# A decoder layer's token tiles: eight of one sequence each become seven flat ones of 128 rows, and the maxima of two heads are taken one head at a time

## What was changed

1. Tokens lie flat: `X` is 128 partitions by 7 tiles instead of 112 by 8, with tile `j` holding tokens 128j to 128j + 127. Layer norms, the broadcast of the first attention's rows (one matmul pair for each tile, its 128 columns of `sel` taken across sequences), the output projection, the transposes `x1` and `t2` and the splits behind them go by seven tiles. The mask `eye` that sums rows for each sequence now marks, in each tile, which rows belong to which sequence. For the queries, whose halves are 448 tokens, `PIECES` cuts tile 3 in two. A tile's output projection waits for the last sequence with a row in it. The copies of `X` to `acc` are 7 transfers of whole tiles instead of 15 pieces.
2. The last steps are dealt anew: there are seven `o` and seven `t2`, `t2` of tile 5 is in the last step and only `t2` of tile 6 comes behind the steps. From step 26 on, `turn(n, 2)` comes ahead of the step's first dense unit instead of behind it.
3. The maxima of heads 0 and 1 are taken one head at a time (two reductions for each head), those of heads 2 and 3 still together; the exponentials of a head wait for that head's own maxima (of 2, 4, 6 and 6 reductions).
4. ScalarE copies keys of the step's first dense unit out of PSUM behind the exponentials of head 0, where it copied them ahead of these.
5. `QSTEP`, the step of the second half's query sums, is 8 instead of 9; `t_parts` is cut in two (`t_parts`, `t_rests`), and its second part moves behind the steps.

```diff
@@ -69,19 +69,30 @@
 UNITS += [(f"k{c}", 1) for c in range(C)] + [("q", 0, c) for c in range(C)]
 UNITS += [("v0", 1), ("s", 1), ("qs", 0)] + [("q", 1, c) for c in range(C)] + [("v1", 1), ("v2", 1)]
-QSTEP = 9
-BIAS_STEPS = (2, 6, 10, 11, 14, 15, 18, 19)
+QSTEP = 8
+BIAS_STEPS = (2, 6, 10, 11, 14, 15, 18)
 STEPS = [((u, b), (v, b)) for b in range(2, B - 1) for u, v in (("k0", "k1"), ("v0", "k2"), ("v1", "k3"), ("v2", "s"))]
 STEPS += [((u, B - 1), (v, B - 1)) for u, v in (("k0", "k1"), ("k2", "k3"), ("v0", "s"), ("v1", "v2"))]
-STEPS += [(None, ("o", 0)), (None, ("o", 1))] + [(("t2", b - 2), ("o", b)) for b in range(2, 7)] + [(("t2", 5), None)]
+STEPS += [(None, ("o", 0)), (None, ("o", 1))] + [(("t2", j - 2), ("o", j)) for j in range(2, NT - 1)]
+STEPS += [(("t2", NT - 3), None), (("t2", NT - 2), None)]
 for i, units in enumerate(STEPS):
     UNITS += [("pv", i - 1)] if i else []
     UNITS += [("qs", 1)] if i == QSTEP else []
     UNITS += [u for u in units if u]
-UNITS += [("pv", N - 1), ("t2", 6), ("o", 7), ("lg", 0), ("t2", 7), ("lg", 1), ("tl",)]
+UNITS += [("pv", N - 1), ("o", NT - 1), ("lg", 0), ("t2", NT - 1), ("lg", 1), ("tl",)]
 AT = {u: i for i, u in enumerate(UNITS)}
+PIECES = [(0, 0, P, 0), (1, 0, P, P), (2, 0, P, 2 * P), (3, 0, HALF - 3 * P, 3 * P)]
+PIECES += [(3, HALF - 3 * P, P, 0)] + [(j, 0, P, j * P - HALF) for j in range(4, NT)]
+def last_batch(j):
+    return (P * j + P - 1) // S
...
@@ -126,15 +137,15 @@
         qscale = at("qscale", 1312, [P, C])
         vbsum = at("vbsum", 1344, [P, C])
         itemp = at("itemp", 1376, [P, 1])
-        stats = at("stats", 1536, [S, B, 6])
-        mv = at("mv", 1728, [S, B, 2])
-        lnx, lnr0, lna, rstd = (at(n, 1792 + 32 * i, [S, B]) for i, n in enumerate(("lnx", "lnr0", "lna", "rstd")))
+        stats = at("stats", 1536, [P, NT, 6])
...
@@ -486,11 +490,12 @@
                 pe.matmul(ps[:, o, 0:IMGP], ones[:, :], ksum[:, :], start=True, stop=True)
                 pe.matmul(ps[:, o, IMGP:KEYS], ones[:, :], KXS[:, b, :], start=True, stop=True).then_inc(fill_mm, 1)
-            def broadcast(b):
-                if b >= 4:
-                    pe.wait_ge(x1_done, b - 3)
-                pe.matmul(ps[0:S, b % 4, :], sel[:, b, :], o4_hi[:, :], start=True, stop=False)
-                pe.matmul(ps[0:S, b % 4, :], sel[:, b, :], o4_lo[:, :], start=False, stop=True).then_inc(broadcast_mm, 1)
+            def broadcast(j):
+                if j >= 4:
+                    pe.wait_ge(x1_done, j - 3)
+                rows = sel[:].rearrange("p b s -> p (b s)")[:, j * P:(j + 1) * P]
+                pe.matmul(ps[:, j % 4, :], rows, o4_hi[:, :], start=True, stop=False)
+                pe.matmul(ps[:, j % 4, :], rows, o4_lo[:, :], start=False, stop=True).then_inc(broadcast_mm, 1)
...
@@ -512,12 +517,12 @@
             pe.wait_ge(ln0_done, 1)
             pe.wait_ge(const_ones, 1)
-            for b in range(B):
-                rows = slice(HD * (b % 4), HD * (b % 4) + HD)
-                pe.matmul(ps[rows, 0, :], rmask[:, b, :], X[:, b, :], start=(b < 4), stop=(b >= 4))
-            for b in range(B):
-                rows = slice(HD * (b % 4), HD * (b % 4) + HD)
-                mm = pe.matmul(ps[rows, 1, 0:1], rmask[:, b, :], mv[:, b, 0:1], start=(b < 4), stop=(b >= 4))
+            for j in range(NT):
+                rows = slice(HD * (j % 4), HD * (j % 4) + HD)
+                pe.matmul(ps[rows, 0, :], rmask[:, j, :], X[:, j, :], start=(j < 4), stop=(j + 4 >= NT))
+            for j in range(NT):
+                rows = slice(HD * (j % 4), HD * (j % 4) + HD)
+                mm = pe.matmul(ps[rows, 1, 0:1], rmask[:, j, :], mv[:, j, 0:1], start=(j < 4), stop=(j + 4 >= NT))
             mm.then_inc(sums_mm, 1)
             ktxt(1, 2)
             pe.wait_ge(mean_done, 1)
...
@@ -739,8 +745,13 @@
                 if n == N - 2:
                     first_product(0, 0, 0, False)
-                dense(STEPS[n][0])
-                turn(n, 2)
+                if n >= 4 * (B - 2) + 2:
+                    turn(n, 2)
+                    dense(STEPS[n][0])
+                else:
+                    dense(STEPS[n][0])
+                    turn(n, 2)
                 dense(STEPS[n][1])
                 if n == N - 2:
...
@@ -801,12 +812,11 @@
             pv(N - 1)
             first_product(0, 0, 0, True)
-            turn_x2(6)
             first_product(0, 0, 1, True)
-            project_out(7)
+            project_out(NT - 1)
             logits(0)
             first_product(0, 0, 2, False)
-            turn_x2(7)
+            turn_x2(NT - 1)
             first_product(0, 0, 2, True)
             gate_up(0, 0, 3)
...
@@ -976,7 +988,7 @@
                 if n >= G:
                     act.wait_ge(turn_mm, 3 * (n - 3))
                 for r in range(r0, r1):
-                    act.wait_ge(max_done, 4 * n + 2 * (r // 2) + 2)
+                    act.wait_ge(max_done, 6 * n + (2, 4, 6, 6)[r])
                     for kind, (k0, k1) in enumerate(((0, IMG), (IMGP, KEYS))):
                         act.activation(prob[g][:, r, k0:k1], ps[0:S, r, k0:k1], ACT.Exp, bias=nmax[:, g, r, kind:kind + 1],
                                        accum_out=psums[:, g, r, kind:kind + 1]).then_inc(exp_done, 1)
...
                 hi(wo_hi[:, c, :], wo_raw[:, c, :]).then_inc(wo_hi_done, 1)
             def split_o(b):
-                until_read(act, ("pv", 4 * b + 3))
+                until_read(act, ("pv", 4 * last_batch(b) + 3))
                 if b == 0:
                     act.wait_ge(fill_mm, AT["v2", B - 1] + 1)
                 elif b >= 2:
                     act.wait_ge(fill_mm, AT["o", b - 2] + 1)
-                hi(ot_hi[b % 2][:, :, :], QF[:, :, b * S:(b + 1) * S]).then_inc(ot_hi_done, 1)
+                hi(ot_hi[b % 2][:, :, :], QF[:, :, b * P:(b + 1) * P]).then_inc(ot_hi_done, 1)
...
                 turned(n, 1)
                 if g == 0 and b and b < B - 1:
                     key_root(b + 1)
-                if n == QSTEP + 1:
+                if n == QSTEP + 2:
                     query_root(1)
-                if m >= 0 and m < 6:
+                if 0 <= m < NT - 2:
                     split_o(m + 1)
+                if m == NT - 1:
+                    x2_root(m - 1)
                 if m >= 2:
                     xt_out(m - 2)
+                if m == NT - 1:
+                    x2_norm(m - 1)
                 first = STEPS[n][0] if m < 2 else None
-                if first and first[0][0] == "k":
-                    dense_out(first)
-                    first = None
                 if n + 2 < N:
                     exps(n + 2, 0, 1)
                 dense_out(first)
@@ -1068,12 +1080,14 @@
                     exps(n + 2, 2, 3 if m >= 1 else 4)
                 if m == 6:
                     split_e(0, 1, 2, C)
-                if m >= 1:
+                if 1 <= m < NT - 1:
                     x2_root(m - 1)
                     if n + 2 < N:
                         exps(n + 2, 3, 4)
                 dense_out(STEPS[n][1])
+                if 1 <= m < NT - 1:
+                    x2_norm(m - 1)
                 if g == 1 and b + 3 < B:
                     ctx_split(b + 3)
                 if n == N - 10:
...
@@ -1093,8 +1107,6 @@
                     split_e(0, 0, 2, C)
                 elif n == N - 3:
                     split_e(0, 1, 0, 2)
-                if m >= 1:
-                    x2_norm(m - 1)
             queries_out(1, 0)
             queries_out(1, 1)
...
@@ -1400,9 +1412,8 @@
             def maxima(n):
                 g = n % G
-                for h in range(2):
-                    dve.wait_ge(score_mm, 2 * n + h + 1)
-                    r = slice(2 * h, 2 * h + 2)
+                for r in (slice(0, 1), slice(1, 2), slice(2, R)):
+                    dve.wait_ge(score_mm, 2 * n + r.start // 2 + 1)
                     for kind, (k0, k1) in enumerate(((0, IMG), (IMGP, KEYS))):
                         dve.tensor_reduce(nmax[:, g, r, kind], ps[0:S, r, k0:k1], AX.X, ALU.max, negate=True).then_inc(max_done, 1)
...
             def x2_add(b):
                 u = ("o", b)
                 dve.wait_ge(fill_mm, AT[u] + 1)
-                dve.tensor_tensor(X[:, b, :], ps[0:S, bank(u), :], X[:, b, :], ALU.add).then_inc(read(u), 1)
+                dve.tensor_tensor(X[:, b, :], ps[:, bank(u), :], X[:, b, :], ALU.add).then_inc(read(u), 1)
             def x2_sums(b):
...
             def xt_rest(b):
                 u = ("t2", b)
                 dve.wait_ge(xt_hi_done, b + 1)
-                t = slice(b * S, (b + 1) * S)
-                lo(xt_lo[:, :, t], in4(ps[:, bank(u), 0:C * S]), xt_hi[:, :, t]).then_inc(read(u), 1)
+                t = slice(b * P, (b + 1) * P)
+                lo(xt_lo[:, :, t], in4(ps[:, bank(u), :]), xt_hi[:, :, t]).then_inc(read(u), 1)
...
-                u, s = ("t2", b), slice((b - 4) * S, (b - 3) * S)
-                p = in4(ps[:, bank(u), 0:C * S])
```

(153 more changed lines are left out.)

42 lines of the change are left out of this document (21 added, 21 removed).

## The program it belongs to

```python
x = x + attn(layernorm(x), Wq, Wkv, Wo, bo)               # 16 heads, 4 key heads, windowed mask
x = x + xattn(layernorm(x), ctx_2048, ...)                # 16 heads of 32
x = x + ffn(layernorm(x), Wg, Wu, Wd, Wr, temperature)    # 8 experts, all run on all tokens

# xattn: q, k, k_img are rms-normalised over the 512 features
txt_x = attention(q, k, v)                                # softmax over 118 text keys
img_x = attention(q, k_img, v_img)                        # softmax over 257 image keys
return linear(txt_x + img_x, o_w, o_b)

# ffn
h = silu(einsum('btd,edf->betf', x, Wg)) * einsum('btd,edf->betf', x, Wu)
out = einsum('bte,betd->btd', weights, einsum('betf,efd->betd', h, Wd))
```

## The kernel as it stood

| | before |
|---|---|
| time, median of 3 runs | 770.77 us (770.46 to 771.46) |
| the profiled execution | 770.44 us, its span 768.4 us |
| TensorE matmul (PE) busy | 747.4 us, 97% of the span |
| VectorE (DVE) busy | 496.2 us, 65% |
| ScalarE (ACT) busy | 381.8 us, 50% |
| GpSimd (POOL) busy | 497.1 us, 65% |
| chain that ended last | PE 80%, DVE 10%, ACT 3% |
| granted TensorE clock | full speed in all 40 slices |

### One profiled run, no edit

The page is one execution under the profiler, slowest core; times in us unless marked ns, Lnnn a source line. Parts: engine busy times, 40 slices in busy tenths (PEclk is TensorE's granted clock), DMA queues, the critical chain, the costliest instruction groups (busy, mean ns, idle before and its releaser), DMA issues.

```text
span 768.4 us, 12409 instructions
## 1 busy us (share of the span) xinstructions
PE 747.4 (97%) x4631; PEld 628.8 (82%) x4631; DVE 496.2 (65%) x788; ACT 381.8 (50%) x960; POOL 497.1 (65%) x408
## 2 busy tenths in 40 slices
PE   5999999999999999999999999999999999999998
PEld 4879887777778766778889898898898898898986
DVE  3678666768777789758736646548348357366463
ACT  4633677778787789556233424334134233334220
POOL 2764358788888767619397956947857668659500
PEclk9999999999999999999999999999999999999999
DMA  9821011011010111170012122031111111111102
GB/s 284 303 75 42 1 42 42 2 42 43 2 43 1 57 56 56 39 220 4 1 55 59 52 88 77 1 110 56 52 59 55 55 55 56 55 60 50 55 1 96
DMA packets 21531, 48.09 MB, mean 63 GB/s; under 512 B 2032, under 2 KB 3568, under 8 KB 20960
## 3 DMA queue, kind: packets, MB, share of 16 engines
q1 hardware_dynamic: 21472, 47.31, 18.4%
HBM read 43.61 MB, written 1.84 MB: 59 GB/s over the span
## 4 chain that ended last, share of the span: by engine, by line
PE 80%; DVE 10%; ACT 3%; SPq 2%; issue 2%; DMA 2%; DVEq 0%; ACTq 0%
PE ps L307 24%; PE ps L309 22%; PE ps L308 22%; PE ps L629 4%; PE ps L612 3%; PE ps L645 2%; DVE tmp L1590 2%; DMA wv_raw<-in_wvT 2%; DVE blk L1595 2%; ACT prob L981 1%; SPq L362 1%; DVE h_lo L1223 1%; DVE u L1590 1%; SPq L361 1%; DVE nmax L1407 0%
## 5 line engine op out<-in xcount | busy, mean ns | idle before, releaser
L1813 POOL TENSOR_TENSOR prob<-prob,prec 112x1028 f32<-112x1028 f32 x64 | 91.4, 1450 | 33.3 <-DVE prec L1412 32.5
L1915 POOL TENSOR_TENSOR w_res<-w_raw,w_hi 128x512 fp32r<-128x512 f32 x56 | 90.7, 1631 | 32.1 <-ACT w_hi L842 31.5
L981 ACT ACTIVATE prob<-ps,nmax 112x257 f32<-112x257 f32 (+1 forms) x256 | 103.3, 431 | 14.7 <-DVE nmax L1407 14.4
L307 PE MATMUL ps<-ed_hi,h_hi 128*128 128x512 f32 x224 | 88.0, 393 | 1.1 <-DVE h_lo L1223 0.9
L1606 DVE SCALAR_TENSOR_TENSOR acc<-ps,wtok,acc 128x512 f32<-128x512 f32 x56 | 41.7, 748 | 72.8 <-PE ps L309 72.7
L308 PE MATMUL ps<-ed_lo,h_hi 128*128 128x512 f32 x224 | 87.2, 390 | 0.0
L309 PE MATMUL ps<-ed_hi,h_lo 128*128 128x512 f32 x224 | 87.2, 389 | 0.0
L308 PE MATMUL ps<-t_lo,w_hi 128*128 128x448 f32 x224 | 82.0, 366 | 0.0
L307 PE MATMUL ps<-t_hi,w_hi 128*128 128x448 f32 x224 | 81.9, 365 | 0.0
L1824 POOL TENSOR_TENSOR ed_lo<-ed_raw,ed_hi 128x512 fp32r<-128x512 f32 x32 | 40.8, 1306 | 53.4 <-ACT ed_hi L842 53.4
L1173 ACT ACTIVATE blk<-blk 128x896 f32<-128x896 f32 x28 | 26.7, 954 | 90.7 <-DVE blk L1590 90.7
(11 more groups left out here) (286 smaller groups left out, 2044.8 us busy)
## 6 DMA issues: line engine op xcount, KB each, us to landing
ed_raw<-in_wd SPq DMA_DIRECT2D x8, 1024.0 KB, 5.4
w_raw<-in_wg SPq DMA_DIRECT2D x7, 1024.0 KB, 5.5
w_raw<-in_wu SPq DMA_DIRECT2D x7, 1024.0 KB, 5.5
ctx_raw<-in_ctxT SPq DMA_DIRECT2D x8, 768.0 KB, 4.6
txt_raw<-in_ctx_txt SPq DMA_DIRECT2D x2, 944.0 KB, 6.8
X<-in_x SPq DMA_DIRECT2D x1, 1792.0 KB, 14.6
out<-acc SPq DMA_DIRECT2D x7, 256.0 KB, 2.0
wk_raw<-in_wkT SPq DMA_DIRECT2D x2, 512.0 KB, 5.4
```

Of the source, the lines that this page charges most:

```text
L307: pe.matmul(o, wh, xh, start=first, stop=False)
L981: act.activation(prob[g][:, r, k0:k1], ps[0:S, r, k0:k1], ACT.Exp, bias=nmax[:, g, r, kind:kind + 1], accum_out=psums[:, g, r, kind:kind + ...
L1813: pool.tensor_tensor(p, p, prec[:, g, :, kind:kind + 1].to_broadcast([S, R, k1 - k0]), ALU.mult)\
L1915: pool.tensor_tensor(results[u][i], sources[u][i], f(w_hi[u][i][:]), ALU.subtract).then_inc(w_lo_done[u], 1)
```

## On the chip

The edit saved 0.81% of the run time.

| | before | after |
|---|---|---|
| time, median | 770.62 us (770.19 to 771.46) | 764.43 us (763.77 to 764.66) |
| the profiled execution | 770.44 us, span 768.4 us | 764.23 us, span 762.4 us |
| TensorE busy | 747.4 us | 740.3 us |
| TensorE idle (span less busy) | 21.0 us | 22.1 us |

The ratio is 0.9919, interval 0.9905 to 0.9932: 6.2 us faster. By these sums TensorE's busy time fell by 7.1 us and its idle time rose by 1.1 us, which looks like the 7.0 us of work that was forecast.

A forecast was written before the change was run, and what follows sets the result against it. TensorE, busy for 97% of the span at the full granted clock, was taken as the bound. The sum was 770.8 - 7.0 (work) - 1.0 (waits) + 0.5 (VectorE) = 763.3 us, within 759.5 to 767.5.

The forecast's parts named there:

- the work taken off TensorE: On TensorE, the bounding engine: projection, broadcast, transposes and first column sums together were to lose 7.0 us.
- the three rows of the output projection: On TensorE: one of eight projections falls away, an eighth of 13.1, 12.6 and 12.5 us, 4.8 us saved.
- The broadcast: First attention's rows on TensorE: an eighth off two passes of 3.2 us each, 0.8 us saved.
- The two sets of transposes: For queries and experts on TensorE: 32 become 28, each set from 4.5 to about 3.9 us, 1.2 us saved together.
- The column sums: The first column sums on TensorE were to give 0.2 us.
- The waits: TensorE's tail: one tile fewer and the third transposition ahead of the dense unit should recover about 1 us of waiting.
- the keys' later copies: ScalarE's key copies: named only as possibly making TensorE wait, with VectorE's longer steps, 0.3 us more in each of 32 steps.
- The maxima by single heads: On VectorE: 0.29 us more per step, 9 us over 32 steps; charged 0.5 us, as heads 0 and 1 get exponentials sooner.
- The earlier third transposition: Moved ahead of the dense unit; with one tile fewer in the tail, it should recover about 1 us of TensorE waits.
- The way in which it was said to end slower: TensorE waits 0.3 us more in each of 32 steps: 9.6 us lost against 8.0 gained, 772.4 us; chance of slower 0.07.

## Afterwards

### Why the prediction was right in its time, and wrong in its sum

**The time.** 763.3 us were predicted, 764.43 measured. That the sum came out so near is luck: the work taken off TensorE was about half of what was forecast, and a gain that the forecast did not have made up more than half of the difference. Below, "the attention" is the part of a trace from the first scores to the first down projection of the experts.

**The failed step: the work taken off TensorE was put at 7.0 us and is about 3.7.** An eighth of the three rows of the output projection (13.1, 12.6 and 12.5 us) was added up to 4.8 us. Each row counts the time its own matmuls cover, and the three kinds of matmul follow each other 0.23 us apart while each is listed with 0.39 us. One projection is twelve starts, 2.8 us, and running the last one four times over lengthened the attention by 8.3 us, 2.8 each. The Trainium skill, "TensorE: Matmul & The Clock Gate", section "Step-by-step: what each phase is for", says that the gap between matmuls issued one behind the other is the number of columns in cycles, because the drain of one overlaps the next; by that rule an estimate for 512 columns at 2.4 GHz is 0.21 us. The trace agrees nearly: the starts here lie 0.23 us apart, at the full granted clock. The broadcast made the same mistake: its two rows gave 0.8 us, while one tile's pair of matmuls starts 0.47 us behind the last tile's. That is 0.5 us for the tile that is gone. The two sets of transposes were forecast to lose 1.2 us and lost 0.4 by their rows (4.5 to 4.2 and 4.4 to 4.3 us): the forecast's 3.9 us is an eighth off 4.5 and leaves out its own longer transposes (280 ns for 264), with which it would have been 4.2. The column sums, forecast at 0.2 us, took 1.9 us before and after. Together that is 2.8 + 0.5 + 0.4 = 3.7 us. With the flat tiles alone (pairs of maxima and the old order on ScalarE) TensorE was listed as busy for 3.1 us less in the attention, where the projections and half of the transposes lie.

**The waits: put at 1 us recovered, and nothing was.** The 4.0 us of waiting for normalised rows went, but 4.0 us came ahead of the third transposition. With the flat tiles alone TensorE stood still for 7.1 us in the attention, against 6.9 before.

**The step that was missing: a wait that counts as busy.** ScalarE copied a new set of keys out of PSUM ahead of the exponentials, stood 0.86 us there until TensorE had made them, and all eight exponentials came late. In the next step the scores of heads 2 and 3 then waited 0.41 us for their banks, in one step of four. The profile shows no idle time for it, since the records of the first pair are listed as running for 0.88 us meanwhile. The forecast named the keys' later copies only as something that might slow TensorE, and its sum gave ScalarE's new order no gain. With that copy alone moved behind the first exponentials, on the kernel before, the kernel took 768.70 us against 771.44 (ratio 0.9965, 0.9952 to 0.9977); with it alone moved back in the changed kernel, 767.53 against 764.43 (in two comparisons, with the kernel before at 770.93 and 770.62). By the attention it is worth 2.3 us each time. The hold-ups that went add up to about 3.1 us (0.4 in each of six steps and 0.3 in each of two); in every kernel with the copy behind, TensorE waits 0.9 us more for GpSimd's division, and in none of the others.

**The maxima by single heads: right that they cost a little.** They cost VectorE 9.4 us of work (9 forecast). The forecast charged 0.5 us net for them. With pairs of maxima again, the attention was 0.3 us shorter (0.2 with the old order of the keys' copy), all of it in the last steps. In a step read closely, ScalarE reaches the keys' copy at the same point either way, so exponentials that start 0.16 us sooner gain nothing there.

**The earlier third transposition: wrong in sign.** Moving it ahead of the dense unit was to recover part of about 1 us. It waits for ScalarE's copy of the first transposes, which had not come yet: 4.0 us of waiting ahead of it in all, where 0.2 us had been. With it behind the dense unit again the attention was 1.1 us shorter, and the kernel took 763.85 us, beside 771.44 for the kernel before. By these figures the flat tiles without this move would have gained about 4 us there instead of 2.9, an estimate that no run of its own shows.

**The sum as measured.** The spans differ by 6.0 us. From the first scores to the first down projection: flat tiles and the new last steps -2.9 (with the loss of 1.1 by the transposition in it), the keys' copy -2.4, the maxima +0.3, together -5.1. Ahead of the first scores: -1.5, of which 0.6 comes in every kernel with flat tiles and 0.9 lies ahead of the first image keys; that piece ran between 35.3 and 36.6 us in kernels whose instructions up to there are the same, so it isn't the change's for certain. The experts: +0.6, and 0.4 or more in every kernel with flat tiles; no run explains it.

**The main cause of the 6.2 us, then, is two things of like size:** one of eight output projections less (2.8 us, the only large work that the flat tiles take off TensorE), and the keys' copy behind the exponentials (2.3 to 2.4 us). The copy is shown by taking it alone out and in. The projection's price is shown by repeating it; that the 2.9 us of the flat tiles are mostly this projection is worked out from TensorE's busy and idle time, since no run takes the projection alone away. The way in which it was said to end slower, with VectorE's longer steps and the keys' later copies making TensorE wait 0.3 us in each step, did not come: the first 22 steps together became 2.3 us shorter (from the first transposition of step 0 to that of step 22, 153.2 us before and 150.9 after; 153.2 with the flat tiles alone, 151.0 with the keys' copy alone).

### What to carry to other kernels

Price a unit of TensorE work, where no wait stands in it, by the distance from its first start to the next unit's start, not by adding the busy times of its rows, which overlap. Where an engine copies a result out in the same queue as urgent work, look whether the copy waits for its producer: put work that is ready ahead of it, and look for the gain in the starts of the instructions that use the banks, because the wait may be listed as busy time. Then look for the next wait that the move brings, here 0.9 us for GpSimd. A transposition or copy moved ahead to hide one wait needs its own input to be there; otherwise it only brings a wait of its own.

### What the runs showed of the hardware that was not expected

VectorE and GpSimd slowed each other by order of arrival. A multiplication of 128x896 on VectorE, both operands in SBUF, took 1.09 us where it started 0.33 us ahead of a GpSimd subtraction (which then took 1.92 us instead of 1.29), and 2.22 us where GpSimd started 0.02 us ahead of it. One such turn cost 1.5 us of the whole kernel, in two kernels that changed nothing near it. The effect itself is in every kernel, the one before too: six of the 28 multiplications of this kind take 1.86 us, each where a GpSimd subtraction of 1.29 us started 0.39 us ahead. The Trainium skill, "SBUF — State Buffer", section "SBUF: two separate sides", says that the two engines share one pair of ports as an exclusive lock, and that, where the VectorE instruction has two inputs from SBUF and the GpSimd one reads SBUF, whichever starts first keeps the pair for its whole instruction. These durations agree nearly: the instruction that comes second ends 0.13 to 0.14 us sooner than if it began only when the first had ended.
